# Layer 0's 1x1 filters as float32 matmuls on quarters of TensorE's array, in a written-out pipeline

### Which function is being tuned?

```python
x0 = conv2d(x, w0, b0, pad=1)                       # 3x3, 64 -> 64 channels
x1 = conv2d(x0, w1, b1, pad=1, groups=c)            # 3x3 depthwise
m = jnp.mean(x0, axis=(2, 3))
x2 = ...                                            # 1-D convolution of m over the channels, + b2
out = x1 + x2[:, 0, :, None, None]
fil = jnp.einsum('oc,bchw->bohw', w3[:, :, 0, 0], out) + b3[None, :, None, None]
filter_x = fil.reshape(b, c, K * K, h, w)           # nine filters for each pixel
xp = jnp.pad(x0, ((0, 0), (0, 0), (1, 1), (1, 1)))
unfold_x = jnp.stack([xp[:, :, i:i + h, j:j + w] for i in range(3) for j in range(3)], axis=2)
out = jnp.sum(unfold_x * filter_x, axis=2)
out = jnp.where(out >= 0, out, 0.2 * out)
out = conv2d(out, wf, bf, pad=1) + pre
```

### What was edited?

The nine filters are now made in plain float32, from weights and a y that are not split. Eight of them go in pairs of taps: four matmuls of 64 x 64, each on one quarter of the array, two of them fed by a copy YS of y with its halves swapped, which two DMAs make for each tile. The ninth tap is one 128 x 128 float32 matmul. The taps rotate through four banks instead of three, and the first convolution keeps one bank instead of two. Matmuls of the other convolutions come in groups of twelve and six between the groups of taps. ScalarE takes x0 out of its bank one step later in its order. VectorE's subtraction for the low part of y goes. The pipeline is written out for all tiles instead of looping.

```diff
@@ layer0_statistics @@
-        w3blk = sb("st_w3blk", [P, 9, P])
+        w3 = t.w3[0][:, :, :].bitcast(F32)
...
-            for w, parts in ((w3blk, t.w3), (w0blk, t.w0), (wfblk, t.wf)):
+            for w, parts in ((w0blk, t.w0), (wfblk, t.wf)):
...
@@ class Tile, pipeline @@
-def pipeline(eng, tiles, per_sample, offsets, body):
...
-    with eng.Fori(0, (hi - lo) // 2) as n:
-        for u in range(2):
-            body({k: Tile(n, lo + u + o, per_sample) for k, o in offsets.items()})
...
+def pipeline(tiles, per_sample, offsets, body):
+
+    for g in range(-max(offsets.values()), tiles - min(offsets.values())):
+        body({k: Tile(g + o, per_sample) if 0 <= g + o < tiles else None for k, o in offsets.items()})
@@ layer0_convolutions @@
-        YH = sb("c_yh", [P, 2, SL * W], F32R)
-        YL = sb("c_yl", [P, 2, SL * W], F32R)
+        Y = sb("c_y", [P, 2, SL * W])
+        YS = sb("c_ys", [P, 2, SL * W])
...
-        p0 = [ctx.enter_context(nc.psum_tensor(f"c_p0{s}", [P, SL * W], F32)) for s in range(2)]
-        p3 = [ctx.enter_context(nc.psum_tensor(f"c_p3{s}", [P, SL * W], F32)) for s in range(3)]
+        p0 = ctx.enter_context(nc.psum_tensor("c_p0", [P, SL * W], F32))
+        p3 = [ctx.enter_context(nc.psum_tensor(f"c_p3{s}", [P, SL * W], F32)) for s in range(4)]
@@ sync @@
+                if y := at_stage["y"]:
+                    sp.wait_ge(y_done, y.n + 1)
+                    wait(sp, y_odd[y.s], 32 * y.half)
+                    sp.dma_start(YS[UP, y.s, :], Y[LO, y.s, :]).then_inc(y_odd[y.s], 16)
+                    sp.dma_start(YS[LO, y.s, :], Y[UP, y.s, :]).then_inc(y_odd[y.s], 16)
@@ scalar @@
-                if x0 := at_stage["x0"]:
-                    act.wait_ge(w0_done, x0.n + 1)
-                    act.activation(X0E[:, in_ring(x0), 1:W + 1], rows(p0[x0.s][:, :]), ACT.Identity,
-                                   bias=b0[:, :]).then_inc(x0_out, 1)
...
+                if x0 := at_stage["x0"]:
+                    act.wait_ge(w0_done, x0.n + 1)
+                    act.activation(X0E[:, in_ring(x0), 1:W + 1], rows(p0[:, :]), ACT.Identity,
+                                   bias=b0[:, :]).then_inc(x0_out, 1)
-            pipeline(act, TILES, PER, {"norm": 6, "x0": 4, "dw": 2, "ysplit": 1, "tsplit": -3, "res": -4}, body)
+            pipeline(TILES, PER, {"norm": 6, "x0": 5, "dw": 2, "y": 1, "tsplit": -3, "res": -4}, body)
@@ tensor @@
             def first_conv(a, todo):
-                    wait(pe, x0_out, a.n - 1)
+                    wait(pe, x0_out, a.n)
...
+            def two_taps(m, k):
+                wait(pe, mult_done, 9 * m.n + (k + -2))
+                a, b = p3[(9 * m.n + k) % 4], p3[(9 * m.n + k + 1) % 4]
+                both = dict(start=True, stop=True)
+                pe.matmul(a[LO, :], w3[LO, k, LO], Y[LO, m.s, :], **both)
+                pe.matmul(b[UP, :], w3[UP, k + 1, UP], Y[UP, m.s, :], **both)
+                pe.matmul(a[UP, :], w3[LO, k, LO], YS[LO, m.s, :], **both)
+                pe.matmul(b[LO, :], w3[UP, k + 1, UP], YS[UP, m.s, :], **both).then_inc(w3_done, 2)
+
+            def one_tap(m, k):
+                wait(pe, mult_done, 9 * m.n + (k + -3))
+                pe.matmul(p3[(9 * m.n + k) % 4][:, :], w3[:, k, :], Y[:, m.s, :], start=True, stop=True).then_inc(w3_done, 1)
-            FIRST = (range(0, 4), range(4, 8), range(8, 12), range(12, 16), range(16, 18)) + (range(1, 1),) * 4
-            FINAL = (range(1, 1),) * 4 + (range(0, 2), range(2, 6), range(6, 10), range(10, 14), range(14, 18))
+            FIRST = (range(0, 12), range(12, 18), range(0, 0))
+            FINAL = (range(0, 0), range(0, 6), range(6, 18))
...
-                for k in range(TAPS):
-                    if m:
-                        wait(pe, mult_done, 9 * m.n + (k - 2))
-                        for n, (w, y) in enumerate(((w3h, YH), (w3h, YL), (w3l, YH))):
-                            last = pe.matmul(p3[k % 3][:, :], w[:, k, :], y[:, m.s, :], start=(n == 0), stop=(n == 2))
-                        last.then_inc(w3_done, 1)
+                for j in range(3):
+                    if m and j < 2:
+                        two_taps(m, 4 * j)
+                        two_taps(m, 4 * j + 2)
+                    elif m:
+                        one_tap(m, 8)
                     if a:
-                        first_conv(a, FIRST[k])
+                        first_conv(a, FIRST[j])
                     if f:
-                        final_conv(f, FINAL[k])
+                        final_conv(f, FINAL[j])
@@ vector @@
-                    if k == 3 and (y := at_stage["ysplit"]):
-                        dve.wait_ge(yh_done, y.n + 1)
-                        dve.tensor_tensor(YL[:, y.s, :], pY[y.s][:, :], YH[:, y.s, :], ALU.subtract)\
-                            .then_inc(yl_done, 1)
```

More of the change, by code:

```diff
@@ L115, in _ @@
                 n += 16
-            for dst, src in ((w3blk, t.w3blk), (w0blk, t.w0blk), (wfblk, t.wfblk)):
+            for dst, src in ((w3, t.w3blk), (w0blk, t.w0blk), (wfblk, t.wfblk)):
                 act.dma_start(dst[:, :, :], src).then_inc(weights_in, 16)
             act.wait_ge(weights_in, 48)
-            for w, parts in ((w3blk, t.w3), (w0blk, t.w0), (wfblk, t.wf)):
+            for w, parts in ((w0blk, t.w0), (wfblk, t.wf)):
                 act.activation(parts[0][:, :, :], w[:, :, :], mybir.ActivationFunctionType.Copy)\
@@ L135, in _ @@
         def _(pool):
-            for n, (w, parts) in enumerate(((w3blk, t.w3), (w0blk, t.w0), (wfblk, t.wf))):
+            for n, (w, parts) in enumerate(((w0blk, t.w0), (wfblk, t.wf))):
                 pool.wait_ge(weights_hi, n + 1)
@@ L139, in _ @@
                     .then_inc(weights_lo, 1)
-            pool.wait_ge(weights_lo, 3)
+            pool.wait_ge(weights_lo, 2)
         @block.tensor
@@ L155, in _ @@
             for k in range(9):
-                last = pe.matmul(p3[:, k * B:(k + 1) * B], w3blk[:, k, :], X2[:, :], start=True, stop=True)
+                last = pe.matmul(p3[:, k * B:(k + 1) * B], w3[:, k, :], X2[:, :], start=True, stop=True)
             last.then_inc(b3_done, 1)
@@ L237, with __init__ @@
 class Tile:
[L241 to L246, removed]
-def pipeline(eng, tiles, per_sample, offsets, body):
[L253 to L261, removed]
-    with eng.Fori(0, (hi - lo) // 2) as n:
-        for u in range(2):
-            body({k: Tile(n, lo + u + o, per_sample) for k, o in offsets.items()})
-    for g in range(hi, tiles - min(offsets.values())):
-        straight(g)
+    def __init__(self, n, per_sample):
+        self.n = n
+        self.half, self.s = divmod(n, 2)
+        self.b, self.i = divmod(n, per_sample)
+def pipeline(tiles, per_sample, offsets, body):
+    for g in range(-max(offsets.values()), tiles - min(offsets.values())):
+        body({k: Tile(g + o, per_sample) if 0 <= g + o < tiles else None for k, o in offsets.items()})
 def wait(eng, sem, value):
@@ L340, in layer0_convolutions @@
         dw_done = sem("c_dw_done")
-        yh_done = sem("c_yh_done")
+        y_done = sem("c_y_done")
         y0_done = sem("c_y0_done")
-        yl_done = sem("c_yl_done")
+        y_odd = [sem(f"c_y_odd{s}") for s in range(2)]
         w3_done = sem("c_w3_done")
@@ L402, in body @@
                                      odd_rows[e, x.b, :, bass.ds(x.i * SL, SL + 1), :]).then_inc(xt_in[x.s], 16)
-            pipeline(sp, TILES, PER, {"xt": 7, "x0": 4, "lrelu": -1, "xr": -3, "fin": -5}, body)
+            pipeline(TILES, PER, {"xt": 7, "x0": 4, "y": 1, "lrelu": -1, "xr": -3, "fin": -5}, body)
             for s in range(2):
@@ L447, in body @@
                     add(m, 3)
-            pipeline(pool, TILES, PER, {"norm": 6, "main": 0, "sum": -1, "tsplit": -3}, body)
+            pipeline(TILES, PER, {"norm": 6, "main": 0, "sum": -1, "tsplit": -3}, body)
         @block.scalar
@@ L459, in body @@
                     act.wait_ge(x0_odd[d.s], 32 * d.half + 32)
-                    wait(act, yl_done, d.n - 1)
+                    wait(act, y_done, d.n - 1)
                     act.activation(rows(pY[d.s][:, :]), X0O[:, at(d), 0:W], ACT.Copy, scale=w1[:, 0:1])\
@@ L466, in body @@
                     act.wait_ge(t_odd[ts.s], 32 * ts.half + 32)
-                    if not (isinstance(ts.n, int) and ts.n == TILES - 1):
+                    if ts.n < TILES - 1:
                         act.wait_ge(t_odd[1 - ts.s], 32 * nxt + 32)
@@ L470, in body @@
                     act.activation(TH[:, ts.s, :, :], TO[:, at(ts, SL + 1), :], ACT.Copy).then_inc(th_done, 1)
-                if y := at_stage["ysplit"]:
+                if y := at_stage["y"]:
                     act.wait_ge(dw_done, 8 * y.n + 8)
                     wait(act, w3_done, 9 * y.n - 9)
-                    act.activation(YH[:, y.s, :], pY[y.s][:, :], ACT.Copy).then_inc(yh_done, 1)
-                if x0 := at_stage["x0"]:
-                    act.wait_ge(w0_done, x0.n + 1)
```

(39 more changed lines are left out.)

### Where does the old version spend its time?

The page is one execution under the profiler, slowest core; times in us unless marked ns, Lnnn a source line. Parts: engine busy times, 40 slices in busy tenths (PEclk is TensorE's granted clock), DMA queues, the critical chain, the costliest instruction groups (busy, mean ns, idle before and its releaser), DMA issues. The chain is left out here.

```text
span 3738.9 us, 75174 instructions
## 1 busy us (share of the span) xinstructions
PE 3206.0 (86%) x23384; PEld 2427.2 (65%) x23384; DVE 2845.4 (76%) x4717; ACT 1424.4 (38%) x2349; POOL 2361.5 (63%) x1289
## 2 busy tenths in 40 slices
PE   0079999999999999999999675678755899999997
PEld 0068888888888888888887575566653555555553
DVE  4569999999999999999999564477744666666661
ACT  0033433333433333333333121277603544444442
POOL 0059988988898998888888400145404555655563
PEclk9999999999999999999999976899977999999998
DMA  9723333333333333333333459764582476776668
GB/s 217 167 67 95 89 94 97 89 94 97 90 96 96 89 96 96 89 97 95 89 95 83 155 207 212 170 154 148 121 159 89 98 172 176 184 177 171 169 146 191
DMA packets 600136, 478.11 MB, mean 128 GB/s; under 512 B 104656, under 2 KB 516112, under 8 KB 595088
## 3 DMA queue, kind: packets, MB, share of 16 engines
q1 hardware_dynamic: 549728, 437.97, 48.4%
q10 hardware_dynamic: 50224, 37.50, 3.4%
HBM read 258.28 MB, written 71.30 MB: 88 GB/s over the span
## 5 line engine op out<-in xcount | busy, mean ns | idle before, releaser
L415 POOL TENSOR_TENSOR c_pr<-c_pr 128x1024 f32<-128x1024 f32 x384 | 960.8, 2502 | 31.3 <-DVE c_pr L586 11.8
L586 DVE SCALAR_TENSOR_TENSOR c_pr<-c_p,b3p,c_x0o 128x512 f32<-128x512 f32 x640 | 476.5, 746 | 82.0 <-PE c_p L544 73.4
L595 DVE SCALAR_TENSOR_TENSOR c_py<-c_x0o,c_w,c_py 128x512 f32<-128x512 f32 x640 | 477.5, 746 | 24.0 <-ACT c_py L461 23.7
L544 PE MATMUL c_p<-c_yh,w_hi 128*128 128x512 f32 x1152 | 456.9, 397 | 7.5 <-DVE c_pr L586 6.3
L544 PE MATMUL c_p<-c_yl,w_hi 128*128 128x512 f32 x1152 | 455.6, 396 | 0.0
L544 PE MATMUL c_p<-c_yh,w_lo 128*128 128x512 f32 x1152 | 454.6, 395 | 0.0
L1793 PE MATMUL s_pc<-s_gw,s_b 128*128 128x512 f32 x960 | 431.3, 600 | 13.4 <-DMA s_gw<-s_g 11.1
L1291 POOL TENSOR_TENSOR r_out<-r_x,r_out 128x1024 f32<-128x1024 f32 x64 | 153.8, 2403 | 447.5 <-DVE r_out L1360 441.3
L441 POOL TENSOR_TENSOR c_xl<-c_x,c_xh 128x650 fp32r<-128x650 f32 x128 | 217.5, 1699 | 272.3 <-ACT c_xh L494 271.8
L470 ACT ACTIVATE c_th<-c_to 128x650 fp32r (+1 forms) x128 | 95.9, 749 | 642.9 <-PE c_pf L513 564.8
L1793 PEld LDWEIGHTS s_pc<-s_gw,s_b 128*128 128x128 f32 x960 | 176.8, 190 | 231.1 <-issue 214.1
(11 more groups left out here) (221 smaller groups left out, 6886.9 us busy)
## 6 DMA issues: line engine op xcount, KB each, us to landing
s_gw<-s_g SPq DMA_DIRECT2D x160, 272.0 KB, 5.3
c_x<-in_x_rows_dram SPq DMA_DIRECT2D x256, 160.0 KB, 3.2
c_x0o<-c_x0e SPq DMA_DIRECT2D x256, 130.0 KB, 2.4
st_x<-in_x_dram SPq DMA_DIRECT2D x64, 512.0 KB, 15.8
c_to<-c_te SPq DMA_DIRECT2D x256, 128.0 KB, 2.5
c_xr<-in_x_dram SPq DMA_DIRECT2D x256, 128.0 KB, 2.9
x<-c_out SPq DMA_DIRECT2D x256, 128.0 KB, 2.5
a_x<-x SPq DMA_DIRECT2D x64, 512.0 KB, 7.6
```

The costliest lines, as they stand in the source:

```text
L415: pool.tensor_tensor(PR[:, 2 * k:2 * k + 2, :], PR[:, 2 * k - 2:2 * k, :], PR[:, 2 * k:2 * k + 2, :], ALU.add).then_inc(add_done, 1)
L544: last = pe.matmul(p3[k % 3][:, :], w[:, k, :], y[:, m.s, :], start=(n == 0), stop=(n == 2))
L586: dve.scalar_tensor_tensor(rows(PR[:, k, :] if k < 8 else PL[:, m.s, :]), rows(p3[k % 3][:, :]), t.b3p[:, bass.ds(m.b, 1), k], shifted(m, ...
L595: dve.scalar_tensor_tensor(y, shifted(d, k), w1[:, k:k + 1], y, ALU.mult, ALU.add)\
```

### What were the times without the change?

| | before |
|---|---|
| time, median of 3 runs | 3745.77 us (3744.23 to 3752.74) |
| the profiled execution's own time | 3741.1 us |
| its span | 3738.9 us |
| PE busy | 3206.0 us (86%) |
| DVE busy | 2845.4 us (76%) |
| POOL busy | 2361.5 us (63%) |
| ACT busy | 1424.4 us (38%) |

### Faster or slower?

Faster: a run takes 3.8% less time than it did.

| | before | after |
|---|---|---|
| time, median | 3745.0 us (3742.85 to 3752.74, 4 runs) | 3601.22 us (3596.89 to 3609.14, 4 runs) |
| ratio | | 0.9615 (95% interval 0.9593 to 0.9637) |
| span of the profiled execution | 3738.9 us | 3595.1 us |

The account below looks back on a forecast made before the run. TensorE was taken to set the pace in layer 0: 8.4 + 3.9 + 0.9 + 0.5 = 13.7 us a tile, expected as 13.85 us, saving 0.85 × 128 = 109 us; forecast 3636 us, range 3560 to 3735.

Parts of the forecast that it names:

- The main cause: Layer 0, TensorE: 27 split matmuls a tile, 6.3 us, give way to four tap pairs, 3.9 us, and one float32 matmul, 0.9 us.
- TensorE sets the pace before and after: Layer 0: TensorE busy all 320 us before; afterwards it needs 13.7 us a tile, VectorE and GpSimd about 13.2 us each.
- The sum of a tile, 13.85 us: Layer 0, TensorE: 8.4 + 3.9 + 0.9 + 0.5 = 13.7 us a tile, expected as 13.85 us with bursts and fewer first-convolution banks.
- A pair: Layer 0, TensorE: two taps on four quarters running at once, priced at 0.95 to 1.0 us, 3.9 us for four.
- Changes of the array's shape and waits: Layer 0, TensorE: four shape changes a tile at 0.13 us each, 0.5 us, plus a little for bursts and banks.
- The gain in layer 0, 0.85 us a tile, 109 us: Layer 0: each of 128 tiles gets 0.85 us shorter, 109 us in all.
- Only two quarters at once, a kernel of 4110 us: Layer 0, TensorE: a pair costs 1.9 us, a tile 17.5 us, the kernel about 4110 us; any slower result had chance 0.14.
- What lies outside this layer stays.: All code outside layer 0: its time does not change, so the whole gain is layer 0's 109 us.

### Why was the prediction right, but for one step?

It forecast 3636 us in a range of 3560 to 3735; 3601 was measured. It had 109 us saved in layer 0 and nothing elsewhere. Measured were 112 us in layer 0 and some 32 us outside it, in the first part of layer 1.

- **The main cause: TensorE's stream per tile became shorter, because four quarters run at once.** Right. Between layer 0's first and last activation a tile went from 14.58 to 13.70 us. Four quarters start within 0.02 us of each other, and a pair of taps costs 0.86 us, as much as one whole tap. So 27 split matmuls, 6.3 us a tile, gave way to 4.3 us of float32 matmuls and about 0.95 us of changes of shape and waits. With the pairs made as whole float32 taps and all else as in the kernel after, the kernel took 3891.6 us (one run), 290 us more than after the change and some 145 us more than before it: float32 without the quarters would have lost. The fourth bank, the grouping and ScalarE's order were not tried with split taps. There they had nothing to gain in the steady stretch: 63 steps of 0.234 us already made up the tile's 14.7 us.
- **TensorE sets the pace before and after.** Right: it was busy for 320 of 320 us before and for 319.20 after the change, though after it a step of some 0.2 us a tile waits for a bank that VectorE has to free. Putting VectorE's subtraction back cost 14 us in the medians, and 9 us in layer 0 by the traces, where 128 x 0.69 = 88 us of work came back. Dropping the subtraction was hardly part of the gain.
- **The sum of a tile, 13.85 us.** Right in total (13.76 us for a steady tile), but by luck: two terms were mis-sized and cancel. A pair was priced at 0.95 to 1.0 us, four at 3.9 us; they cost 4 x 0.86 = 3.4 us. Changes of the array's shape and waits were put at 0.5 + 0.15 us; they cost about 0.95 us. The steps are 0.33 us into the quarters and 0.54 us out of them, where 0.236 and 0.43 us are usual. The Trainium skill, TensorEngine Tiling (Array Packing), Key Properties, says that a change of tiling mode drains the engine. The longer steps fit that; the trace shows their length, not the drain itself.
- **The gain in layer 0, 0.85 us a tile, 109 us.** Near the 112 us measured, again with some luck: a steady tile gained 0.97 us (14.73 to 13.76), and the first and last tiles less.
- **Only two quarters at once, a kernel of 4110 us**, was the strongest way to the other side. The timeline rules it out: four start together.
- **"What lies outside this layer stays."** This step failed. The loop of layer 1's first part is the same code, but the change moved it. Before, TensorE's code was fetched anew in each turn, 17 packets of 16 KB in two turns, a branch back took 4.4 us, and the two turns took 112.6 us; after, nothing was fetched, a branch took 0.23 us, and they took 77.3 us. Of these 35 us, 22 were TensorE's idle time and 14 its matmuls at a lower granted clock (0.71 before, 0.85 after). Shifting the code of the kernel before by 97 instructions, with 48 tiny matmuls behind layer 0's last tile, gave 33 us (3713.8 us) with layer 0 unchanged. Shifting that of the kernel after by 171 instructions, with 85 tiny matmuls, brought the fetches back and made the kernel 48 us slower (3648.9 us). In the traces the two turns took 38 us more, and the tiny matmuls themselves put layer 1 off by some 11 us. Writing the pipeline of the kernel before out, and nothing else, gave 36 us (3711.2 us), by this loop (35 us shorter), and nothing in layer 0, which took 7 us more.

So the place of the loop decides whether it is fetched; by what rule stays open. The Trainium skill, Runtime: NRT & Kernel Launch, Instruction fetch mechanics, says that an engine's code is refilled in blocks of 16 KiB, 256 instructions, that TensorE's instruction memory is 128 KiB, 2048 instructions, and that a taken branch to a target outside the current window of two pages waits for a fetch. The trace agrees on the size of the packets, and on the wait where code was fetched: 4.4 us a branch. By the window of two pages a loop of about 1602 instructions, 6.3 blocks, would be fetched at each branch back. It was in the kernel before and was not in the kernel after, and the measurement decides. By a count of the trace's records the loop starts 133 into a stretch of 256 in the kernel before and in the shifted kernel after, where it is fetched, and between 215 and 230 in the five others, where it is not. Taken as it stands, the count puts the fetched loop into seven blocks and the other into eight, so the number of blocks does not explain the fetch, unless the count's unknown offset turns this round. No other places were tried.

### What carries over to other kernels?

Where a contraction and its output are half the array wide, float32 on four quarters at once can cost less than three split matmuls on the whole array: here 0.86 us for two taps against 6 x 0.234 = 1.4 us. Group the quarters, because changing the array's shape costs something: here about 0.35 us there and back, by the longer steps on both sides. A change that alters the amount of code ahead of a hardware loop can move the time of that loop by tens of microseconds: look at the loop's branch records and the instruction queue before giving such a difference to the change itself. A probe that shifts code has a time of its own, which must be taken off: 85 tiny matmuls took 14.9 us here.

### What did the runs show that was not expected?

- A loop of about 1602 TensorE instructions either stayed on hand (0 fetches, 38.9 and 38.5 us a turn in the kernel after) or was fetched anew in each turn (47.8 and 64.9 us in the kernel before), with the same instructions. Shifting the code ahead of it switched the fetch off in the one kernel and on in the other.
- A whole 128 x 128 float32 matmul of 512 columns and two taps on quarters both take 0.86 us, at a granted clock of 1.00.
- With 0.69 us of work put back on VectorE, which was busy for 308.69 of 320 us, a tile took 0.07 us more (13.77 instead of 13.70 us): the busy time held slack.
